# k sum read from PSUM, and a new order of kv, m and the weight sums in an attention and FFN block

## The edit

VectorE's product of q and k sum reads k sum straight from its PSUM bank, and ScalarE's copy of k sum to SBUF is replaced by two activations that write bv times k sum (behind q times k sum); VectorE then adds this to the kv product in one instruction instead of two. TensorE makes m of batch 1 before q's transposes, sums |W2| after them, and makes the kv product of batch 2 behind both output products of batch 1; an output product takes its two tiles for one half of the contraction, then for the other. ScalarE sums |W1| between the exponentials of the two batches, copies m and q_t before it rounds W1, and takes q_t and m of batch 2 by turns. VectorE makes q times k sum of batch 2 before kv of batch 1, and kv of batch 2 between the residual and the statistics of batch 1's second half. On GpSimd one k addition goes ahead of the first subtraction of batch 2, b1 times W2 behind the first rstd of batch 2, and the low parts of the hidden layer start only when VectorE has normalised the second half of batch 2.

```diff
 kv_product(b), TensorE
-                pe.wait_ge(ksum_ready, b + 1)
+                pe.wait_ge(bv_k_sum, ND * b + ND)
 o_product(b, t), TensorE
-                for j in (2 * t, 2 * t + 1):
-                    for c in range(ND):
-                        pe.wait_ge(m_ready, ND * b + c + 1)
-                        pe.wait_ge(qt_ready, ND * b + c + 1)
-                        last = mm(..., c == 0, c == ND - 1)
+                for c in range(ND):
+                    pe.wait_ge(m_ready, ND * b + c + 1)
+                    pe.wait_ge(qt_ready, ND * b + c + 1)
+                    for j in (2 * t, 2 * t + 1):
+                        last = mm(..., c == 0 and j % 2 == 0, c == ND - 1 and j % 2 == 1)
 order on TensorE
             g_half(1, 1)
+            m_product(0)
+            q_transpose(0)
             second_weight_total()
-            q_transpose(0)
-            m_product(0)
-            kv_product(1)
             o_product(0, 0)
             o_product(0, 1)
+            kv_product(1)
             q_transpose(1)
             m_product(1)
 ScalarE
-            def k_sum_out(b):
-                act.wait_ge(ksum_done, b + 1)
-                if b == 1:
-                    act.wait_ge(w_scaled, 1)
-                nc.scalar.copy(k_sum[b][:, :], ps[:, KV[b], 0:D]).then_inc(ksum_ready, 1)
+            def bv_times_k_sum(b):
+                act.wait_ge(s_w["consts"], 16)
+                act.wait_ge(q_times_ksum, b + 1)
+                for h in range(ND):
+                    d = slice(h * P, (h + 1) * P)
+                    nc.scalar.activation(bv_sum[b][:, d], ps[:, KV[b], d], ACT.Identity,
+                                         scale=bv_col[:, h:h + 1]).then_inc(bv_k_sum, 1)
 order on ScalarE (m_out and qt_out now take one half each)
+            sums(0)
             exp_tile(1, 0)
             exp_tile(1, 1)
-            k_sum_out(0)
             exp_tile(1, 2)
-            sums(0)
+            bv_times_k_sum(0)
             exp_tile(1, 3)
             gt_out(0)
             sums(1)
-            k_sum_out(1)
+            bv_times_k_sum(1)
+            gt_out(1)
+            for h in range(ND):
+                m_out(0, h)
+            for c in range(ND):
+                qt_out(0, c)
             w_round(0, 0)
             w_clip(0, 0)
-            gt_out(1)
-            qt_out(0)
-            m_out(0)
             w_round(0, 1)
             w_clip(0, 1)
+            for c in range(ND):
+                qt_out(1, c)
+                m_out(1, c)
             w_round(1, 0)
-            qt_out(1)
-            m_out(1)
             w_clip(1, 0)
             x1_high(0)
 VectorE
             def q_by_k_sum(b):
-                dve.wait_ge(ksum_ready, b + 1)
+                dve.wait_ge(ksum_done, b + 1)
                 nc.vector.tensor_tensor(qk_sum[:, :, :], qk_exp[b][:, :, 0:D],
-                                        k_sum[b][:, :].unsqueeze(1).to_broadcast([P, NJ, D]),
+                                        ps[:, KV[b], 0:D].unsqueeze(1).to_broadcast([P, NJ, D]),
                                         ALU.mult).then_inc(q_times_ksum, 1)
             def kv_finish(b):
                 dve.wait_ge(kv_done, b + 1)
+                dve.wait_ge(bv_k_sum, ND * b + ND)
+                nc.vector.tensor_tensor(kv_raw[b][:, :], ps[:, KV[b], D:2 * D], bv_sum[b][:, :], ALU.add).then_inc(kv_biased, 1)
-                for h in range(ND):
-                    d = slice(h * P, (h + 1) * P)
-                    nc.vector.scalar_tensor_tensor(kv_raw[b][:, d], k_sum[b][:, d], bv_col[:, h:h + 1],
-                                                   ps[:, KV[b], D + h * P:D + (h + 1) * P], ALU.mult, ALU.add).then_inc(kv_biased, 1)
 order on VectorE
             weight_scale(0)
+            q_by_k_sum(1)
             kv_finish(0)
-            q_by_k_sum(1)
             denominators(1)
             den_reciprocals(1)
             weight_scale(1)
             q_normalise(1)
-            kv_finish(1)
             residual1(0, 0)
             statistics1(0, 0)
             residual1(0, 1)
+            kv_finish(1)
             statistics1(0, 1)
 order on GpSimd
             k_over_tiles(0, 2)
+            k_over_tiles(0, 3)
             qk_less_top(1, 0)
-            k_over_tiles(0, 3)
             qk_less_top(1, 1)
...
             rstd_1(0, 1)
+            rstd_1(1, 0)
             b1_times_w2(0)
-            rstd_1(1, 0)
             rstd_1(1, 1)
+            pool.wait_ge(x1_ready[0], NJ + 2)
             for f in range(0, NF, 2):
                 h_low(0, f)
```

More of the change, by code:

```diff
@@ L82, in attention_ffn_block @@
         gt = per_batch("gt", [P, ND, D])
-        k_sum = per_batch("k_sum", [P, D])
+        bv_sum = per_batch("bv_sum", [P, D])
         kv_raw = per_batch("kv_raw", [P, D])
@@ L150, in attention_ffn_block @@
         ksum_done = sem("ksum_done")
-        ksum_ready = sem("ksum_ready")
+        bv_k_sum = sem("bv_k_sum")
         g_done = sem("g_done")
@@ L323, in o_product @@
             def o_product(b, t):
-                for j in (2 * t, 2 * t + 1):
-                    for c in range(ND):
-                        pe.wait_ge(m_ready, ND * b + c + 1)
-                        pe.wait_ge(qt_ready, ND * b + c + 1)
-                        last = mm(ps[:, O[b][t], (j % 2) * D:(j % 2 + 1) * D],
-                                  q_t[b][:, c, j * P:(j + 1) * P], m[b][:, c, :], c == 0, c == ND - 1)
+                for c in range(ND):
+                    pe.wait_ge(m_ready, ND * b + c + 1)
+                    pe.wait_ge(qt_ready, ND * b + c + 1)
+                    for j in (2 * t, 2 * t + 1):
+                        last = mm(ps[:, O[b][t], (j % 2) * D:(j % 2 + 1) * D], q_t[b][:, c, j * P:(j + 1) * P],
+                                  m[b][:, c, :], c == 0 and j % 2 == 0, c == ND - 1 and j % 2 == 1)
                 last.then_inc(o_done, 1)
@@ L495, in gt_out, with m_out, qt_out @@
                 nc.scalar.copy(gt[b][:, :, :], halves(ps[:, G[b], :])).then_inc(gt_ready, 1)
-            def m_out(b):
-                for h in range(ND):
[L499 to L505, removed]
+            def m_out(b, h):
+                act.wait_ge(m_done, ND * b + h + 1)
+                nc.scalar.copy(m[b][:, h, :], ps[:, M[b][h], 0:D]).then_inc(m_ready, 1)
+            def qt_out(b, c):
+                act.wait_ge(qt_done, ND * b + c + 1)
+                nc.scalar.copy(q_t[b][:, c, :], ps[:, QT[b][c], :]).then_inc(qt_ready, 1)
             def normalise1(b):
@@ L619, in kv_finish @@
                 dve.wait_ge(kv_done, b + 1)
+                dve.wait_ge(bv_k_sum, ND * b + ND)
+                nc.vector.tensor_tensor(kv_raw[b][:, :], ps[:, KV[b], D:2 * D], bv_sum[b][:, :], ALU.add).then_inc(kv_biased, 1)
                 if b == 0:
                     dve.wait_ge(s_w["consts"], 16)
-                for h in range(ND):
-                    d = slice(h * P, (h + 1) * P)
-                    nc.vector.scalar_tensor_tensor(kv_raw[b][:, d], k_sum[b][:, d], bv_col[:, h:h + 1],
-                                                   ps[:, KV[b], D + h * P:D + (h + 1) * P], ALU.mult, ALU.add).then_inc(kv_biased, 1)
-                dve.wait_ge(kv_biased, ND * b + ND)
+                dve.wait_ge(kv_biased, b + 1)
                 nc.vector.tensor_tensor(heads(kv_t[b][:, :]), heads(kv_raw[b][:, :]),
```

## What the kernel has to compute

```
q, k, v = x @ Wq.T + bq, x @ Wk.T + bk, x @ Wv.T + bv      # 16 heads of 16, x is (16, 512, 256)
q_kern, k_kern = exp(q - max(q, head)), exp(k - max(k, head))
kv    = einsum('bhsd,bhse->bhde', k_kern, v)
k_sum = sum(k_kern, over s)
denom = einsum('bhqd,bhd->bhq', q_kern, k_sum) + 1e-6
y = (q_kern @ kv) / denom;  x = layernorm(x + y @ Wo.T + bo)
quantize(W) = clip(round(W / (mean(|W|) + 1e-5)), -1, 1)
h = relu(x @ quantize(W1).T + b1)                           # 256 -> 1024
x = layernorm(x + h @ quantize(W2).T + b2)                  # 1024 -> 256
```

## Where the time went without the edit

| | us |
|---|---|
| median of 3 executions | 79.06 (78.87 to 88.04) |
| profiled execution, its own time | 78.93 |
| its span on the slowest core | 77.1 (cores: 76.0 to 77.1) |
| PE busy | 70.9 (92%) |
| DVE busy | 55.0 (71%) |
| POOL busy | 44.5 (58%) |
| ACT busy | 40.9 (53%) |

### Its profile

How to read it: one execution, slowest core, us unless ns; L and a number is a source line. 1 busy time by engine, 2 the same in 40 slices (tenths; PEclk the granted TensorE clock), 3 DMA queues, 4 the chain that set the end, 5 groups by cost and what they waited for, 6 DMA issues and landing times.

```text
span 77.1 us, 1130 instructions; the slowest of 8 cores (76.0 to 77.1 us)
## 1 busy us (share of the span) xinstructions
PE 70.9 (92%) x382; PEld 59.4 (77%) x382; DVE 55.0 (71%) x115; ACT 40.9 (53%) x62; POOL 44.5 (58%) x64
## 2 busy tenths in 40 slices
PE   6999999999999699999999999999999999999600
PEld 6978746664887599989678888888889999999500
DVE  0000079999799989998899999999897007995640
ACT  6000003444499889997909499899771000367310
POOL 3000008899998905303484087759818999887420
PEclk9999999999999999999999999999999999999995
DMA  0789999999870079790000000000000999502822
GB/s 0 261 186 312 350 266 261 297 339 232 239 284 6 8 100 164 113 167 0 4 0 0 0 8 0 0 4 0 0 0 4 136 166 174 76 0 98 310 68 68
DMA packets 4854, 9.07 MB, mean 118 GB/s; under 512 B 368, under 2 KB 3056, under 8 KB 4848
## 3 DMA queue, kind: packets, MB, share of 16 engines
q1 hardware_dynamic: 2736, 6.90, 29.6%
q0 software_dynamic: 2112, 2.10, 19.1%
HBM read 5.85 MB, written 1.05 MB: 89 GB/s over the span
## 4 chain that ended last, share of the span: by engine, by line
PE 54%; DVE 21%; POOL 14%; issue 6%; POOLq 1%; DVEq 0%
PE ps L255 52%; POOL k_tok L770 7%; POOL qk_pre L760 5%; DVE qk_max L585 3%; DVE qk_pre L580 2%; DVE xs L669 2%; DVE stats L654 2%; DVE xs L647 2%; DVE qk_exp L614 2%; PE ps L348 2%; DVE den L600 2%; DVE qk_sum L593 1%; DVE kv_raw L624 1%; POOL rstd L788 1%; POOLq L35 1%
## 5 line engine op out<-in xcount | busy, mean ns | idle before, releaser
L760 POOL TENSOR_TENSOR qk_pre<-qk_pre,qk_max 128x512 f32<-128x512 f32 x8 | 8.4, 1061 | 10.9 <-DVE qk_max L585 10.9
L255 PE MATMUL ps<-w2q,h_hi 128*128 128x256 f32 x64 | 14.6, 276 | 0.0
L255 PE MATMUL ps<-w2q,h_lo 128*128 128x256 f32 x64 | 14.6, 276 | 0.0
L462 ACT ACTIVATE qk_exp<-qk_pre 128x512 f32<-128x512 f32 x8 | 5.0, 629 | 15.3 <-POOL qk_pre L760 15.2
L580 DVE TENSOR_TENSOR qk_pre<-ps,rest_sb 128x512 f32<-128x512 f32 x8 | 5.5, 683 | 10.1 <-PE ps L255 10.0
L793 POOL TENSOR_TENSOR h_lo<-qk_pre,h_hi 128x512 fp32r<-128x512 f32 x8 | 11.2, 1817 | 1.7 <-ACT qk_pre L528 1.7
L255 PEld LDWEIGHTS ps<-w2q,h_lo 128*128 128x128 f32 x64 | 12.0, 188 | 0.1
L255 PEld LDWEIGHTS ps<-w2q,h_hi 128*128 128x128 f32 x64 | 12.0, 188 | 0.0
L533 ACT ACTIVATE xs<-xs,shift,rstd 128x256 f32<-128x256 f32 x7 | 4.2, 602 | 11.2 <-POOL shift L831 11.2
L255 PE MATMUL ps<-x_hi,w1q 128*128 128x512 f32 x32 | 9.9, 401 | 0.0
L255 PE MATMUL ps<-x_lo,w1q 128*128 128x512 f32 x32 | 9.6, 392 | 0.0
(11 more groups left out here) (82 smaller groups left out, 141.8 us busy)
## 6 DMA issues: line engine op xcount, KB each, us to landing
w<-w_t SPq DMA_DIRECT2D x4, 512.0 KB, 13.0
xs<-bo_b_rows POOLq DMA_DIRECT2D x4, 512.0 KB, 6.2
xs<-x SPq DMA_DIRECT2D x2, 512.0 KB, 11.8
xt_second<-x_second SPq DMA_DIRECT2D x1, 512.0 KB, 7.3
wvo<-wvo_t SPq DMA_DIRECT2D x1, 512.0 KB, 13.5
out<-xs SPq DMA_DIRECT2D x1, 512.0 KB, 2.9
out<-xs SPq DMA_DIRECT2D x4, 128.0 KB, 1.9
lead_sb<-lead_second SPq DMA_DIRECT2D x1, 384.0 KB, 5.2
```

Of the source, the lines that this page charges most:

```text
L255: return nc.tensor.matmul(dst, lhs, rhs, start=start, stop=stop)
L462: nc.scalar.activation(qk_exp[b][:, j, :], qk_pre[:, j, :], ACT.Exp).then_inc(exp_done, 1)
L760: nc.gpsimd.tensor_tensor(heads(qk_pre[:, j, :]), heads(qk_pre[:, j, :]), qk_max[:, j, :].unsqueeze(2).to_broadcast([P, 2 * HEADS, HD]), A ...
```

## On the chip

Run time went down by 0.55%.

The whole change takes 0.9945 of the time before (95% interval 0.992 to 0.997), about 0.43 us less than 79.06 us. The median of 21 executions, 83.94 us, is no measure of it: in 14 of them some cores ran at a granted TensorE clock of 0.82 to 0.89, and the ratio leaves such executions out, before and after.

A forecast was written before the change was run, and what follows sets the result against it. The prediction took TensorE to bound the kernel from 26 to 42 us; minus 0.6, minus 0.5 and plus 0.65 made about minus 0.4 us, likeliest 78.6 us, range 77.9 to 79.5.

The forecast's parts named there:

- TensorE bounds the stretch and only its idle time counts: From 26 to 42 us: TensorE 15.8 us busy of 16, other engines matter only where it waits; ceiling about 1.2 us.
- Reading k sum from PSUM frees GpSimd, minus 0.6 us: Before the second k sum: first q times k sum falls from 2.16 to about 1.2 us, closing TensorE's 0.6 us wait.
- The normalisation beside b1 times W2 falls to about 0.7 us and a 0.3 us wait goes: Before the last x1 transposes: moving GpSimd's b1 times W2 cuts the 1.50 us normalisation and removes TensorE's wait.
- Of the 0.5 us wait for m of batch 2, only some 0.2 us stays: Before batch 2's output product: TensorE's old 0.5 us wait shrinks to some 0.2 us.
- Copies of m and q_t ahead of the output product, plus 0.35: Batch 1: ScalarE copies m, then q_t, directly ahead of the output product, leaving TensorE about 0.35 us idle.
- the late kv, plus 0.3: Batch 2's kv finish, behind both output products: its m product and copies leave TensorE about 0.3 us idle.

## Looking back

### Why the prediction was nearly right

The forecast was about 0.4 us less, well within 2%, because TensorE has hardly any idle time to give back. Measured was 0.9945 (0.992 to 0.997), some 0.43 us less. **The main cause: the front of the change (k sum read from PSUM for batch 1, |W1| summed before batch 2's exponentials, one GpSimd addition of k moved ahead) closed 0.56 us of idle time before the second k sum and 0.14 us before the first; the other moves saved 0.25 us more behind it, and placing kv of batch 2 behind both output products of batch 1 cost 0.71 us.** With 0.03 us in the last stretch that makes minus 0.21 us on core 1. With the front alone the kernel took 0.9925 of the time before (0.989 to 0.996); with the whole change but for the place of batch 2's kv it took 0.9864 (0.983 to 0.990).

- *TensorE bounds the stretch and only its idle time counts.* Right. VectorE and GpSimd instructions in the whole change became shorter by 0.95 us (q times k sum, 2.16 to 1.21) and 0.97 us (the addition, 1.72 to 0.75), and TensorE's second k sum moved by what it had idled. Holding the low parts of the hidden layer back on GpSimd, which then waited 1.37 us, cost nothing: from the first hidden product to the last matmul it was 30.67 us before and 30.70 after.
- *Reading k sum from PSUM frees GpSimd, minus 0.6 us.* Right in size: the second k sum came 5.91 instead of 6.47 us after the first. The Trainium skill, "SBUF — State Buffer", section "Who interferes with whom", says that a VectorE instruction with two inputs in SBUF contends with a GpSimd instruction that reads SBUF; the trace agrees, with 2.16 us for the product and 1.72 us for GpSimd's addition beside each other before, and 1.21 us for the product beside GpSimd's subtractions, themselves no longer than elsewhere, once k sum came from PSUM. That the bank read closes the whole gap was not shown: it was tried without the other moves only at a granted clock of 0.83, where TensorE needed 6.83 us for this stretch and there was no gap. By an estimate from the trace of before it is worth about 0.5 of the 0.56 us. What the sum of the forecast lacked is 0.14 us before the first k sum, 9.33 to 9.19 us, which the kernels with the earlier k addition show at full clock.
- *The normalisation beside b1 times W2 falls to about 0.7 us and a 0.3 us wait goes.* Right: 1.50 to 0.74 us, and from the x1 transposes to the last output product TensorE took 0.87 instead of 1.15 us.
- *Of the 0.5 us wait for m of batch 2, only some 0.2 us stays.* **Wrong; this is the step that failed.** From m of batch 2 to its output product it was 1.17 us before and 1.16 after. The forecast gave no reason for the drop; the one move that bears on this wait is that ScalarE copies q_t and m by turns. But after the change ScalarE had been idle for 0.65 us when it copied m, and the output product began 0.06 us after that copy (36.63 against 36.57 us): half of the m product and then the 0.37 us copy follow each other, and no other matmul stands between. In the kernel with kv of batch 2 put back and the same turns it was 1.06 us, 0.11 less than before, and no more. The sum of the forecast entered minus 0.5 for this wait and the one before the x1 transposes together, without dividing it; they gave 0.28 and 0.01.
- *Copies of m and q_t ahead of the output product, plus 0.35, and the late kv, plus 0.3.* Right in kind, a little small. Without the kv product, which takes 0.89 us in either place, the time from kv of batch 1 to the first output product went from 4.54 to 5.00 us, plus 0.46; q transposes to m of batch 2 went from 0.87 to 1.14 us, plus 0.27. What the prediction did not say is that both are mostly one cause, the late kv product. With it put back ahead of the output products, the kernel saved 0.27 us in each of these places, and 0.17 us in the output products and in the wait ahead of batch 2's.

The terms by the trace: minus 0.14, minus 0.56, minus 0.28, plus 0.73, about minus 0.25 us, where the forecast had minus 0.6, minus 0.5 and plus 0.65, that is minus 0.45. That the total came near the measured 0.43 us is in part luck: about 0.25 us of its gains didn't come and its losses were 0.08 us too small, while 0.14 us of gain was missing in it. The rest, 0.43 less 0.25, no trace explains; the interval of the ratio reaches down to 0.24 us.

### What to carry to other kernels

When one engine is busy nearly all of a stretch, list its idle times, and price each reordering by which of them it fills or opens; work on other engines counts only through them. An independent product is worth most exactly where the busy engine waits for a copy: moving kv of batch 2 away from there cost 0.71 us, though not one instruction was added to TensorE. Before a change of many moves is kept or dropped as a whole, try its parts: here the whole gained 0.5%, its front alone 0.8% (not told apart from the whole by the times, only by the stretches), and all but the move of kv 1.4%.

### What the runs showed of the hardware

- The granted clock slows TensorE and not the others, so it decides where idle time is. With the front alone, the 24 matmuls of the G products took 6.48 us at 0.83 instead of 5.34 at full clock, while VectorE's product of q and k sum took 1.21 us and GpSimd's single addition of k 0.74 us at either. That kernel gained 0.75% at full clock (0.9925) and nothing at 0.83 (0.9993).
- Contention between VectorE and GpSimd moved in part. The product of q and k sum fell by 0.95 us and the first GpSimd addition by 0.97, but the four normalisations of q, which now meet the next additions, rose from 1.49 to 1.96 us. That time was off TensorE's path here.
- Two large SBUF inputs are not needed for it: VectorE's tensor_scalar with one large input (and one value per partition of mv and rstd) took 1.50 us for two beside GpSimd's b1 times W2 and 0.74 us without it. The same section of the Trainium skill, "SBUF — State Buffer", names tensor_scalar among the operations that can enter a two-port mode and contend; this pair of numbers agrees with it.
- Over the cores of one execution at full clock, TensorE's stretch from the second k sum to the first hidden product repeats to about 0.02 us (16.04 to 16.05 us on all eight cores before), and the two stretches ahead of it together to about 0.1 us, while VectorE's first addition behind the loads starts at 8.7 to 10.2 us. So stretches between fixed instructions of one profile show differences that whole times show only over many executions.
